# Softmax denominators of an adjacency attention layer moved from GpSimd sums to VectorE passes, with new orders on all engines

**Profiler page.** How to read it: one execution, slowest core, us unless ns; L and a number is a source line. 1 busy time by engine, 2 the same in 40 slices (tenths; PEclk the granted TensorE clock), 3 DMA queues, 4 the chain that set the end, 5 groups by cost and what they waited for, 6 DMA issues and landing times.

```text
span 191.6 us, 2725 instructions; the slowest of 8 cores (188.4 to 191.6 us)
## 1 busy us (share of the span) xinstructions
PE 170.0 (89%) x891; PEld 142.9 (75%) x891; DVE 121.8 (64%) x331; ACT 77.2 (40%) x150; POOL 83.2 (43%) x74
## 2 busy tenths in 40 slices
PE   6867959599099997499999999999999999999994
PEld 6765738388088785478878978898888898988873
DVE  2389968589275993073963641927436856688863
ACT  2284830977603561443330372064422163334420
POOL 1256899999995999969900100110010000200000
PEclk9999999879859999669999999999999999999999
DMA  6798593000000000000000000000000000010215
GB/s 134 224 340 271 84 269 108 2 0 0 0 5 0 0 0 0 0 0 3 0 2 3 0 0 0 0 3 0 2 0 3 0 0 2 0 58 0 109 55 219
DMA packets 5677, 9.08 MB, mean 47 GB/s; under 512 B 928, under 2 KB 1696, under 8 KB 5664
## 3 DMA queue, kind: packets, MB, share of 16 engines
q1 hardware_dynamic: 5664, 8.92, 15.6%
HBM read 6.82 MB, written 2.10 MB: 47 GB/s over the span
## 4 chain that ended last, share of the span: by engine, by line
PE 62%; POOL 24%; DVE 5%; DMA 4%; issue 2%; ACT 1%; SPq 0%; POOLq 0%
PE bank L655 16%; PE bank L656 16%; PE bank L657 16%; POOL p_term L301 10%; POOL p_sum L304 5%; PE bank L775 4%; PE bank L776 4%; DMA ae_f<-adj_ext_dram 4%; POOL p_sum L296 3%; POOL h_lo L288 2%; PE bank L740 2%; PE bank L788 2%; POOL rstd L279 2%; PE bank L660 1%; DVE bn L1002 1%
## 5 line engine op out<-in xcount | busy, mean ns | idle before, releaser
L301 POOL TENSOR_SCALAR p_term<-v_row,col_c,col_b 128x512 f32<-128x512 f32 x12 | 24.9, 2072 | 0.0
L309 POOL TENSOR_TENSOR r_norm<-sq_lm,minus_half 128x2 f32<-128x2 f32 x4 | 2.7, 689 | 38.7 <-DVE sq_lm L1130 38.7
L1112 DVE SCALAR_TENSOR_TENSOR z_lo<-z_hi,bank 128x512 fp32r<-128x512 f32 x16 | 10.8, 685 | 13.2 <-ACT z_hi L479 13.2
L279 POOL TENSOR_TENSOR rstd<-var,minus_half 128x2 f32<-128x2 f32 x7 | 5.0, 708 | 31.2 <-DVE var L1012 31.2
L775 PE MATMUL bank<-z_hi 128*128 128x256 f32 x64 | 16.0, 289 | 0.0
L304 POOL TENSOR_TENSOR p_sum<-p_sum,p_term 128x512 f32<-128x512 f32 x12 | 15.4, 1282 | 1.0
L776 PE MATMUL bank<-z_hi,z_lo 128*128 128x256 f32 x64 | 15.5, 282 | 0.0
L479 ACT ACTIVATE z_hi<-bank 128x512 fp32r<-128x512 f32 x16 | 9.5, 600 | 13.7 <-PE bank L657 12.4
L655 PE MATMUL bank<-p_hi,ha_hi 128*128 128x512 f32 x32 | 14.7, 460 | 0.0
L1002 DVE BATCH_NORM_STATS2 bn<-x_res 128x6 f32<-128x512 f32 x16 | 10.6, 682 | 5.5 <-DMA x_res<-x_dram 5.5
L656 PE MATMUL bank<-p_lo,ha_hi 128*128 128x512 f32 x32 | 13.9, 435 | 0.0
(11 more groups left out here) (142 smaller groups left out, 482.4 us busy)
## 6 DMA issues: line engine op xcount, KB each, us to landing
x_res<-x_dram SPq DMA_DIRECT2D x8, 256.0 KB, 6.4
out_dram<-x_res SPq DMA_DIRECT2D x7, 256.0 KB, 2.1
k_both<-w_v_dram SPq DMA_DIRECT2D x4, 256.0 KB, 7.6
x_res<-w_o_t_dram SPq DMA_DIRECT2D x4, 256.0 KB, 7.5
h<-w_lang_t_dram SPq DMA_DIRECT2D x2, 512.0 KB, 10.1
k_both<-w_grav_t_dram SPq DMA_DIRECT2D x2, 512.0 KB, 6.7
ae_f<-adj_ext_dram SPq DMA_DIRECT2D x1, 258.0 KB, 6.9
adjz<-adj_dram SPq DMA_DIRECT2D x1, 256.0 KB, 9.1
```

The costliest lines, as they stand in the source:

```text
L279: pool.tensor_tensor(rstd[:, layer, n], var[:, layer, n], minus_half[:], ALU.pow).then_inc(s_rstd[layer], 1)
L301: pool.tensor_scalar(p_term[:, j % 2], v_row[:, n % 2], col_c[:, n, j:j + 1], col_b[:, n, j:j + 1], ALU.max, ALU.mult).then_inc(s_part, 1)
L1112: dve.scalar_tensor_tensor(out=z_lo[:, e], in0=z_hi[:, e].bitcast(fp32), scalar=-2.0, in1=z_bank[kind, i, e][:], op0=ALU.mult, op1=ALU.add ...
```

**Old kernel.**

- times of three runs: 192.66, 205.65, 205.75 us
- profiled execution's own time: 193.31 us
- its span, slowest core: 191.6 us (188.4 to 191.6)
- mean granted TensorE clock of the cores: 0.955 to 0.982
- TensorE busy: 170.0 us (89%)
- VectorE busy: 121.8 us (64%)
- GpSimd busy: 83.2 us (43%)
- ScalarE busy: 77.2 us (40%)

**Reference program.**

```python
# layer 0, per batch; x here is relu(layernorm(input)), wm is adj (256 x 256)
q = einsum('c,bcn->bn', wq, x)
k = einsum('c,bcn->bn', wk, x)
scores = q[:, None, :] + k[:, :, None]
scores = where(scores > 0, scores, 0.01 * scores)
att = softmax(scores, axis=-1)
agg = einsum('bcn,bmn->bcm', x, att)
out = relu(einsum('oc,bcm->bom', wm, agg) + bm[None, :, None])
...
# layer 1, per batch; h is relu(layernorm(x)), causal_mask is adj
z_l, z_g, v = h @ W_lang.T, h @ W_grav.T, h @ W_V.T
A_l = relu(zn @ zn.T) * not_eye          # zn: rows of z_l over their norms
A_g = exp(-squared_distances(z_g) / (2 sigma^2)) * not_eye
K = w_l * row_stochastic(A_l * adj) + (1 - w_l) * row_stochastic(A_g * adj)
out = (K @ v) @ W_O.T
```

**Patch.** Z is summed otherwise: per batch, TensorE lays q out as a row (`less_row`), ScalarE makes rows c and b of it (`q_rows`) and a column v of k (`v_column`), and VectorE takes max(c, v) * b over all 512 values of n in one pass per block of 128 values of m, with a running sum into `z_sum` (`z_part`). The sums on GpSimd, their transposes and the reduction are gone. The extended adjacency is loaded, split and used in two halves. The lists of all engines, and the banks, are in a new order: for instance attention of batch 2 now stands behind the transposes of batches 0 and 1 and three z blocks.

```diff
-        v_row = sb("v_row", [128, 2, N])
-        p_term = sb("p_term", [128, 2, N])
+        c_row = sb("c_row", [128, 2, N])
+        z_term = sb("z_term", [128, 2, N])
         p_hi, p_lo = sb("p_hi", [128, RING, N], fp32r), sb("p_lo", [128, RING, N], fp32r)
-        p_sum = sb("p_sum", [128, N])
         rz_row = sb("rz_row", [128, 2, N])
...
-            def load_ae():
-                sp.dma_start(ae_f[:], adj_ext.rearrange("(t p) n -> p t n", p=128)).then_inc(s_aef, 16)
+            def load_ae(t):
+                sp.dma_start(ae_f[:, t], adj_ext.rearrange("(t p) n -> p t n", p=128)[:, t]).then_inc(s_aef[t], 16)
...
             load_x(0, 0)
+            load_ae(0)
             load_x(0, 1)
-            load_ae()
+            load_ae(1)
             load_weight(V, 0)
...
-            def p_first(n):
-                pool.wait_ge(s_vrow, n + 1)
-                pool.wait_ge(s_cols, n + 1)
-                if n:
-                    pool.wait_ge(s_tt, n)
-                pool.tensor_scalar(p_sum[:], v_row[:, n % 2], col_c[:, n, 0:1], col_b[:, n, 0:1], ALU.max, ALU.mult
-                                   ).then_inc(s_part, 1)
-
-
-            def p_add(n, j):
-                pool.tensor_scalar(p_term[:, j % 2], v_row[:, n % 2], col_c[:, n, j:j + 1], col_b[:, n, j:j + 1],
-                                   ALU.max, ALU.mult).then_inc(s_part, 1)
-                pool.wait_ge(s_part, (2 * NB - 1) * n + 2 * j)
-                pool.tensor_tensor(p_sum[:], p_sum[:], p_term[:, j % 2], ALU.add).then_inc(s_part, 1)
-
...
             norm_scale(0, 1)
-            p_first(0)
-            p_add(0, 1)
             h_low(1, 0)
             h_low(1, 1)
-            p_add(0, 2)
-            norm_scale(0, 2)
-            p_add(0, 3)
-            h_low(2, 0)
-            p_first(1)
-            h_low(2, 1)
-            p_add(1, 1)
-            norm_scale(0, 3)
-            p_add(1, 2)
-            p_add(1, 3)
-            weight_low(GRAV, 0)
-            h_low(3, 0)
-            h_low(3, 1)
             weight_low(LANG, 0)
             weight_low(LANG, 1)
+            norm_scale(0, 2)
+            h_low(2, 1)
+            weight_low(LANG, 2)
+            h_low(2, 0)
+            norm_scale(0, 3)
+            h_low(3, 0)
+            weight_low(LANG, 3)
+            h_low(3, 1)
+            norm_scale(1, 0)
+            norm_scale(1, 1)
+            weight_low(GRAV, 0)
             adj_mask()
-            weight_low(LANG, 2)
-            norm_scale(1, 0)
-            weight_low(LANG, 3)
-            p_first(2)
-            p_add(2, 1)
-            p_add(2, 2)
-            p_add(2, 3)
-            norm_scale(1, 1)
             weight_low(GRAV, 1)
             weight_low(GRAV, 2)
             weight_low(GRAV, 3)
-            p_first(3)
-            p_add(3, 1)
-            p_add(3, 2)
-            p_add(3, 3)
             norm_scale(1, 2)
...
-            def ae_high():
-                act.wait_ge(s_aef, 16)
-                copy(ae_hi[:], ae_f[:]).then_inc(s_aehi, 1)
+            def ae_high(t):
+                act.wait_ge(s_aef[t], 16)
+                copy(ae_hi[:, t], ae_f[:, t]).then_inc(s_aehi, 1)
...
             def v_exp(n):
                 act.wait_ge(s_kr, n + 1)
+                act.activation(kr_bank[n][:], kr_bank[n][:], ACT.Exp, scale=SLOPE - 1.0).then_inc(s_vexp, 1)
+
+            def v_column(n):
+                act.wait_ge(s_arg, n + 1)
+                act.activation(col_v[:, n], k_pos[:, n], ACT.Exp, scale=SLOPE - 1.0).then_inc(s_colv, 1)
+
+
+            def q_rows(n):
+                act.wait_ge(s_qr, n + 1)
                 if n >= 2:
-                    act.wait_ge(s_part, (2 * NB - 1) * (n - 1))
-                act.activation(v_row[:, n % 2], kr_bank[n][:], ACT.Exp, scale=SLOPE - 1.0).then_inc(s_vrow, 1)
-                act.activation(kr_bank[n][:], kr_bank[n][:], ACT.Exp, scale=SLOPE - 1.0).then_inc(s_vexp, 1)
+                    act.wait_ge(s_zsum, NB * (n - 1))
+                act.activation(c_row[:, n % 2], qr_bank[n][:], ACT.Exp, scale=1.0 - SLOPE).then_inc(s_crow, 1)
+                act.activation(qr_bank[n][:], qr_bank[n][:], ACT.Exp, scale=SLOPE).then_inc(s_brow, 1)
...
-                pe.wait_ge(s_aelo, 1)
+                pe.wait_ge(s_aelo, t + 1)
...
+            def less_row(n, *free):
+                ready(*free)
+                pe.wait_ge(s_arg, n + 1)
+                pe.wait_ge(s_ident, 2)
+                for j in range(NB):
+                    mm = column_to_row(qr_bank[n][:, j * 128:(j + 1) * 128], q_less[:, n, j:j + 1])
+                mm.then_inc(s_qr, 1)
...
-            def total(n, *free):
-                ready(*free)
-                pe.wait_ge(s_part, (2 * NB - 1) * (n + 1))
-                for j in range(NB):
-                    mm = pe.transpose(tt_bank[n][:, j * 128:(j + 1) * 128], p_sum[:, j * 128:(j + 1) * 128], ident[:])
-                mm.then_inc(s_tt, 1)
...
             adj_half(0, 0)
+            adj_half(3, 0)
             adj_half(1, 0)
+            adj_half(2, 0)
             adj_half(0, 1)
-            adj_half(2, 0)
             adj_half(1, 1)
             adj_half(2, 1)
-            adj_half(3, 0)
             adj_half(3, 1)
             q_row(0)
-            wov_part(0, 0)
+            wov_part(2, 0)
+            k_row(0, s_qmax, 1)
+            wov_part(1, 0)
+            wov_part(1, 1)
+            wov_part(2, 1)
+            less_row(0)
+            wov_part(2, 2)
+            wov_part(0, 0, s_halo, 1)
             wov_part(0, 1)
-            wov_part(1, 0, s_qmax, 1)
-            k_row(0)
-            wov_part(1, 1)
-            wov_part(1, 2)
             wov_part(0, 2)
             wov_part(0, 3)
+            wov_part(1, 2)
             wov_part(1, 3)
-            wov_part(2, 0, s_halo, 2)
-            wov_part(2, 1)
-            wov_part(2, 2)
-            wov_part(3, 0, s_halo, 1)
             wov_part(2, 3)
-            adj_h(1, 0)
-            adj_h(1, 1, s_ovlo, 2)
-            adj_h(1, 2, s_halo, 3)
-            adj_h(1, 3, s_ovlo, 1)
+            adj_h(1, 0, s_zsum, 4)
+            adj_h(1, 1, s_halo, 3)
+            adj_h(1, 2, s_halo, 4)
+            adj_h(1, 3, s_halo, 2)
+            wov_part(3, 0, s_ovlo, 1)
             wov_part(3, 1)
-            q_row(1, s_ovlo, 3)
+            q_row(1, s_ovlo, 2)
+            k_row(1, s_plo, 4)
+            less_row(1, s_ovlo, 3)
             wov_part(3, 2)
+            attend(0, 0, s_halo, 5)
+            rz_to_row(0, s_halo, 6)
             wov_part(3, 3)
-            k_row(1, s_halo, 4)
-            total(0, s_qmax, 2)
-            attend(0, 0, s_plo, 4)
-            adj_h(2, 0, s_zsum, 1)
-            adj_h(2, 1, s_halo, 5)
-            adj_h(2, 2, s_halo, 7)
-            rz_to_row(0, s_halo, 6)
-            adj_h(2, 3, s_ovlo, 4)
-            attend(0, 1, s_halo, 8)
-            q_row(2, s_rz, 1)
-            total(1, s_plo, 8)
-            attend(1, 0, s_qmax, 3)
-            k_row(2, s_halo, 10)
-            adj_h(3, 0, s_halo, 9)
-            adj_h(3, 1, s_halo, 11)
-            adj_h(3, 2, s_x1[1], 1)
-            adj_h(3, 3, s_x1[0], 1)
-            rz_to_row(1, s_zsum, 2)
+            attend(0, 1, s_qmax, 2)
+            adj_h(2, 0, s_ovlo, 4)
+            adj_h(2, 1, s_halo, 7)
+            adj_h(2, 2, s_halo, 8)
+            adj_h(2, 3, s_x1[0], 1)
+            rz_to_row(1, s_zsum, 8)
+            attend(1, 0, s_rz, 1)
+            q_row(2, s_x1[1], 1)
+            attend(1, 1, s_plo, 8)
+            adj_h(3, 0, s_qmax, 3)
+            adj_h(3, 1, s_halo, 10)
+            adj_h(3, 2, s_halo, 9)
+            adj_h(3, 3, s_x1[0], 2)
+            k_row(2, s_x1[1], 2)
+            h2_transpose(0, 0, s_halo, 11)
+            h2_transpose(0, 1, s_rz, 2)
             q_row(3, s_halo, 12)
-            attend(1, 1, s_rz, 2)
-            attend(2, 0, s_qmax, 4)
-            h2_transpose(0, 0, s_halo, 13)
-            attend(2, 1, s_plo, 12)
-            h2_transpose(0, 1, s_x1[1], 2)
-            k_row(3, s_x1[0], 2)
+            less_row(2, s_qmax, 4)
             v_block(0, 0, s_htlo, 1)
-            total(2, s_htlo, 2)
-            h2_transpose(1, 0, s_halo, 16)
-            h2_transpose(1, 1, s_halo, 15)
-            v_block(0, 1, s_halo, 14)
+            less_row(3, s_halo, 16)
+            k_row(3, s_halo, 15)
+            h2_transpose(1, 0, s_htlo, 2)
+            h2_transpose(1, 1, s_halo, 14)
+            v_block(0, 1, s_halo, 13)
             z_block(LANG, 0, 0, s_htlo, 4)
-            rz_to_row(2, s_zsum, 3)
             z_block(LANG, 0, 1, s_htlo, 3)
-            z_block(LANG, 0, 2, s_rz, 3)
-            z_block(LANG, 0, 3, s_zlo[LANG], 1)
-            attend(3, 0, s_x1[0], 3)
+            z_block(LANG, 0, 2, s_zlo[LANG], 1)
+            attend(2, 0, s_zsum, 12)
+            attend(2, 1, s_vlo, 1)
+            z_block(LANG, 0, 3, s_plo, 12)
+            rz_to_row(2, s_zsum, 16)
+            attend(3, 0, s_zlo[LANG], 2)
             attend(3, 1, s_zlo[LANG], 4)
```

(323 more changed lines are left out.)

229 lines of the change are left out of this document (92 added, 137 removed).

**Effect.** The kernel now needs 8.2% less time.

The changed kernel took 176.65 us in the median (176.46 to 178.76); against the kernel before the ratio is 0.918 (0.908 to 0.928), so it is 8.2% faster. Some executions of any kernel are slow, with a lower granted clock on a die, as the two of 205.65 and 205.75 us of the kernel before; the ratios leave them out. In the 13 runs made beside the experiments the kernel before took 193.1 us in the median.

The account below looks back on a forecast made before the run. The prediction took the end to be set by when TensorE's full part starts, with VectorE the early limit after the change. Span 191.6 - 9 + 5.8 - 2.5 = about 186 us, time 187 against 192.7, range 180 to 194.

Parts of the forecast that it names:

- The first part: Up to about 80 us: TensorE busy only 7.05 to 7.85 us of most 10 us stretches, GpSimd 9.76 to 9.92.
- 16 VectorE passes at 740 + 83 ns: New z passes on VectorE, priced like the p_lo pass plus reading its sum: 13.2 us, less 2.8 us for old reductions.
- VectorE becomes the early limit: Before the layer-2 transposes of batch 1: VectorE's early work done at about 68 us, transposes near 71, 9 us earlier.
- Attention of batch 2 falls behind the start of the full part: 24 attention matmuls of batch 2 at 0.24 us now come after the layer-2 transposes start: 5.8 us added.
- the full part: From 80 us to the end before the change, opened by batch 1's layer-2 transposes: TensorE hardly pauses.
- the clock there comes back: From 80 to 90 us the granted clock of 0.75 cost about 2.5 us, mostly kept by a steadier TensorE.
- The way to the slower side: Some 30 us of p and Z work on VectorE from 72 to 102 us starves TensorE: 197 us; slower given 0.12.

**Why the prediction had the right side and a third of the size.**

The main cause of the measured 16 us (193.1 to 176.65) is that 48.6 us of sums left GpSimd. Before, TensorE waited 8.6 us and VectorE 6.5 us for their result, and short steps that other engines wait for stood behind them in GpSimd's list. The new orders are what keeps VectorE's 16 new passes from taking that gain back. Both are shown by runs. With 12 of the 16 blocks of the old sum left out and nothing else touched, the kernel before took 181.1 us: 12 us gained in the old orders. With 28 operations of the same kinds and sizes put back on GpSimd, whose results nobody reads, the changed kernel took 194.6 us: all 18 us gone. With the new way to Z in the old orders it took 196.3 us, nothing gained; with 12 of its 16 VectorE passes left out it took 185.8. The same 12 passes are worth 10.4 us in the old orders and 0.7 us, which is within the spread, in the new.

Point by point:

- *The first part, up to about 80 us, is not TensorE's, and what ends it is the norm step of batch 1, which stands behind the sums on GpSimd.* Right, but the queue ahead of that step was the smaller part of the gain. Before, the variance was there at 72.4 us and GpSimd came to it at 77.1; with the change GpSimd stands waiting for it. Of the 17.4 us by which the transposes start earlier, 13.2 lie ahead of this step, where VectorE had waited 6.5 us for the transposed sums. The Trainium skill, in "Trainium Architecture — The Big Picture", section "The five engines, in one table", says GpSimd isn't for streaming elementwise work and puts it at half the speed of VectorE; the trace agrees for the add (1282 ns there, 684 for a 128x512 tensor-tensor operation on VectorE) and shows more for the max-and-multiply (2072 beside 740 ns).
- *16 VectorE passes at 740 + 83 ns, 13.2 us.* Right as durations: 739 + 81 ns, 12.6 us in all by the busy time.
- *VectorE becomes the early limit; its 54 us of work at 87% busy are through at about 68 us, so the transposes start near 71.* This is the step that failed. They started at 62.4 us, 8.6 us before that, on the slowest core of the profiled execution, and at 59.8 us on one that kept its clock; the 8.6 us are nearly all of the 9.5 us by which the span (176.5 us) fell short of the forecast 186. Two terms of it were wrong. The work: I took what VectorE did up to 80 us for what has to be done before the norm step; the change has 49.9 us of it by then, not 54. The pace: I took about the busy share that it had in a kernel in which it waited for others (6.5 us for the transposed sums alone); it rose to (49.9 - 4.0) / (59.3 - 10) = 93%. And the premise under both is wrong: leaving out 12 of the passes gives 0.7 us, though VectorE is busy 9.3 to 10 us of every 10 from 30 to 60. Here a nearly full engine was no limit; the trace fits the reading that its new list does the steps that others need ahead of the z passes, as TensorE's waits for one such step, the low part of `ha`, were 1.5 us, and 7.4 us with the same passes in the old lists.
- *Attention of batch 2 falls behind the start of the full part, plus 5.8 us; the clock there comes back, minus 2.5 us.* Their sum held: from the transposes to the end it took 114.1 us of span, before 111.8, and 115.1 by that sum. The granted clock from 80 to 90 us went from 0.75 to 1.00; the two terms were not measured apart. What the sum left out is that the clock was low ahead of the start as well (0.66 from 50 to 60 us): of the 15.1 us of span that the slowest core lost, 9.4 are time in which TensorE did nothing, and 5.7 are shorter busy time (170.0 to 164.3 us). Those I put down mostly to the clock, whose mean on that core rose from 0.955 to 0.990; no run shows it alone.
- *The way to the slower side: VectorE must pass 30 us of work from 72 to 102 us, and TensorE starves.* It did not happen: VectorE was busy 10.00 of 10 us from 70 to 80, TensorE too, and TensorE had no pause from 60 to 160 us. But something like it is real, and it was the orders that kept it away: with the new passes in the old orders TensorE was busy only 8.37 us of 80 to 90 and 17.16 us of 100 to 120, where it had no pause before. It waited 1.6 and 2.8 us there for steps of VectorE behind blocks of four passes, though ahead of the second block VectorE had itself waited 5.9 us for the exponentials. Earlier on, such a block stood ahead of a step that frees a bank, and TensorE waited 5.5 us there; 12 of these passes cost 10.4 us in all. That this kernel took 196.3 us, near the 197 given for the slower side, is luck: most of its pauses lie elsewhere.

The reasoning missed that the parts of the change are no sum of terms. The new orders with GpSimd loaded gain nothing (194.6 us), the new way to Z in the old orders gains nothing (196.3 us), and the whole gains 16. The Trainium skill's "Perfetto Trace Analysis", section "Optimization Strategy", says that interleaving stretches in which different engines are the most contended may help. The runs agree as far as they go: with the new way to Z in both, the old orders took 196.3 us, the new ones, with z passes in groups of one to three between other work, 176.65; but these two differ in more than that.

What stays open: how the cost of the sums in the kernel before divides between the wait for their result and the steps queued behind them, since the run without 12 blocks takes away both. No run has the new orders with the old way to Z. The old orders with four sums on GpSimd (181.1 us) and with four passes on VectorE (185.8 us) differ by 4.7 us, and no run tells how much of it is the row of q, its two exponentials, or their late place. Which of the new lists, TensorE's, VectorE's or ScalarE's, does the hiding was not separated. And whether the adjacency in halves gains is not settled: in one piece four runs took 176.6 to 181.0 us, in halves 176.5 to 178.8.

**What to carry to other kernels.**

Look at what stands behind long work in an engine's list, not only at who waits for its result: 28 operations whose results nobody read cost 18 us, with short norm steps and low parts of operands behind them. When work moves to an engine, its price is its place: the same 12 passes cost 10.4 us in blocks of four ahead of a step that TensorE waited for, and 0.7 us spread through a reordered list. The busy share did not tell which: from 10 to 60 us VectorE was 83% busy where they cost 10.4 us, and 92% where they cost 0.7. So estimate the engine's list again up to the instruction that opens the next part, with its waits taken out, and not from the busy share that it had while it waited for the engine that is relieved.

**What the runs showed of the hardware that I had not expected.**

A short wait early on can cost twice. In the changed kernel TensorE of one core waited 2.4 us for the first low part of h, was granted 0.83 of the clock from 10 to 20 us, and that core ended at 176.5 us; another waited 1.1 us, kept 1.00, and ended at 174.0. In the run with the loaded GpSimd TensorE waited 3.6 us; the next three 258-column matmuls took 0.36, 0.28 and 0.28 us, and from 30.2 to 33.2 us they took 0.42 us each, then 0.28 us again (their start-to-start distances 0.21 and 0.12 us): the lower of the two clock levels, 1.2 GHz, and then 2.4 GHz. So the lower level came a little after the wait, not at its end:

```profile
28.73 0.36 PE L674 MATMUL bank<-ae_hi,h_hi 128*128 128x258 f32 x1 [3.62 <-POOL h_lo L292]
28.92 0.28 PE L675 MATMUL bank<-ae_lo,h_hi 128*128 128x258 f32 x1
29.05 0.28 PE L676 MATMUL bank<-ae_hi,h_lo 128*128 128x258 f32 x1
29.86 0.53 PE L674 MATMUL bank<-ae_hi,h_hi 128*128 128x258 f32 x1 [0.54 <-POOL h_lo L292]
...
32.99 0.42 PE L676 MATMUL bank<-ae_hi,h_lo 128*128 128x258 f32 x1
...
33.64 0.28 PE L674 MATMUL bank<-ae_hi,h_hi 128*128 128x258 f32 x1
```

Two small VectorE steps of 128x4 numbers took 0.2 us in most places and 1.2 to 1.3 us in some. In the old lists with the new way to Z each of two such long ones ended when a GpSimd instruction ended (the row at 51.89 stands for two, of about 1.3 us each). The z passes, which read a PSUM bank, took 738 ns beside the loaded GpSimd and 739 without. No run was made to find the cause:

```profile
49.41 2.53 POOL L287 TENSOR_TENSOR h_lo<-h,h_hi 128x512 fp32r<-128x512 f32 x2 [5.52 <-ACT h_hi L342]
...
50.74 1.21 DVE L1047 TENSOR_SCALAR q_less<-qk,q_max 128x4 f32<-128x4 f32 x1
51.87 1.33 DVE L1048 TENSOR_SCALAR k_pos<-qk,q_max 128x4 f32<-128x4 f32 x1
51.89 2.52 POOL L302 TENSOR_TENSOR lang_lo<-h,lang_hi 128x512 fp32r<-128x512 f32 x2
```
